# Feature matmuls of linear attention: two halves of 64 partitions in place of one contraction over 128

**Profiler page.** The page is one execution under the profiler, slowest core; times in us unless marked ns, Lnnn a source line. Parts: engine busy times, 40 slices in busy tenths (PEclk is TensorE's granted clock), DMA queues, the critical chain, the costliest instruction groups (busy, mean ns, idle before and its releaser), DMA issues.

```text
span 336.1 us, 10388 instructions
## 1 busy us (share of the span) xinstructions
PE 303.3 (90%) x4080; PEld 260.7 (78%) x4080; DVE 241.4 (72%) x621; ACT 184.7 (55%) x411; POOL 101.2 (30%) x173
## 2 busy tenths in 40 slices
PE   5463876899999999999999999999999999999992
PEld 4341644667988899889987999799979988899991
DVE  5526675498857877777878686867787799577863
ACT  2352547874775664655663675466556552573340
POOL 7222051214222322252224321523043233133331
PEclk9695698999999999999999999999999999999997
DMA  7688042740123021402140123002100210000000
GB/s 258 232 235 280 14 127 76 224 128 2 31 68 104 2 54 33 125 2 52 38 125 2 32 54 99 33 8 66 57 11 4 53 34 2 2 2 18 2 16 14
DMA packets 14210, 22.84 MB, mean 68 GB/s; under 512 B 2321, under 2 KB 10577, under 8 KB 14161
## 3 DMA queue, kind: packets, MB, share of 16 engines
q1 hardware_dynamic: 13138, 21.27, 21.3%
q10 hardware_dynamic: 1024, 0.92, 0.9%
HBM read 16.60 MB, written 0.92 MB: 52 GB/s over the span
## 4 chain that ended last, share of the span: by engine, by line
PE 81%; DVE 8%; issue 4%; ACT 3%; POOL 2%; DMA 1%; POOLq 0%; ACTq 0%; SPq 0%; DVEq 0%
PE pu L582 21%; PE pd L600 12%; PE ps L519 6%; PE ppv L507 6%; PE ps L487 5%; PE pa L390 5%; PE pa L410 4%; PE pa L417 3%; DVE mx L849 3%; PE pa L462 3%; PE pa L428 3%; PE pa L439 2%; PE ppv L546 2%; PE ps L496 2%; PE pa L399 2%
## 5 line engine op out<-in xcount | busy, mean ns | idle before, releaser
L849 DVE TENSOR_REDUCE mx<-ps 112x1 f32<-112x375 f32 x128 | 65.4, 540 | 16.2 <-PE ps L487 16.0
L1049 POOL TENSOR_TENSOR hd_l<-hd,hd_h 128x224 f16<-128x224 f32 x64 | 40.0, 629 | 108.6 <-ACT hd_h L738 104.8
L582 PE MATMUL pu<-x2h,wex_l 128*128 128x112 f16 x512 | 67.1, 213 | 0.4 <-DVE hd L955 0.4
L582 PE MATMUL pu<-x2h,wex_h 128*128 128x112 f16 x512 | 67.0, 213 | 0.0
L582 PE MATMUL pu<-x2l,wex_h 128*128 128x112 f16 x512 | 67.0, 213 | 0.0
L695 ACT ACTIVATE pr<-ps 125x448 f32<-125x448 f32 x96 | 48.6, 543 | 19.0 <-PE ps L519 16.0
L582 PEld LDWEIGHTS pu<-x2h,wex_l 128*128 128x128 f16 x512 | 41.4, 98 | 4.3 <-issue 1.6
L935 DVE SCALAR_TENSOR_TENSOR acc<-pd,gate,acc 112x256 f32<-112x256 f32 x56 | 26.9, 481 | 21.4 <-PE pd L600 21.1
L727 ACT ACTIVATE th<-pu 128x224 f32<-128x224 f32 x64 | 22.9, 357 | 33.6 <-PE pu L582 32.6
L487 PE MATMUL ps<-kp,qp 128*112 128x375 f16 x128 | 37.8, 342 | 2.7 <-ACT qp L679 1.2
L582 PEld LDWEIGHTS pu<-x2h,wex_h 128*128 128x128 f16 x512 | 37.6, 98 | 0.0
(11 more groups left out here) (124 smaller groups left out, 585.2 us busy)
## 6 DMA issues: line engine op xcount, KB each, us to landing
wex<-in_w_experts SPq DMA_DIRECT2D x8, 768.0 KB, 5.5
vx<-in_ctx_rows SPq DMA_DIRECT2D x8, 408.0 KB, 3.2
kc<-in_ctx_cols SPq DMA_DIRECT2D x8, 375.0 KB, 4.3
kp<-kc_h SPq DMA_DIRECT2D x64, 46.9 KB, 2.0
x_both_in<-in_x_both SPq DMA_DIRECT2D x8, 240.0 KB, 3.6
kp<-kc_l SPq DMA_DIRECT2D x32, 46.9 KB, 2.4
out<-yo ACTq DMA_DIRECT2D x8, 112.0 KB, 1.9
tail_in<-in_w_tail SPq DMA_DIRECT2D x1, 776.0 KB, 7.2
```

The source lines that it names most:

```text
L582: mm = nc.tensor.matmul(pu[e % 2][:, m * T:(m + 1) * T], ws[:, e, c:c + 128], xs[:, p, k], start=(n == 0), stop=(n == 3 * KT - 1))
L849: nc.vector.tensor_reduce(mx[:, h:h + 1], psc[h % 2][0:T, 0:S2], AX_X, ALU.max).then_inc(max_ready.sem, 1)
L1049: nc.gpsimd.tensor_tensor(hd_l[:, e % NH], hd[:, e % 2], hd_h[:, e % NH], ALU.subtract).then_inc(hd_low.sem, 1)
```

**Old kernel.**

| what | value |
|---|---|
| median of 3 runs | 339.49 us (335.36 to 341.07) |
| profiled execution | 337.9 us, span in the trace 336.1 us |
| busy: PE, PEld, DVE, ACT, POOL | 303.3, 260.7, 241.4, 184.7, 101.2 us |
| chain of waits, by engine | PE 81%, DVE 8%, issue 4%, ACT 3%, POOL 2%, DMA 1% |
| TensorE clock granted, mean | 0.959 of full speed (lower at the start) |

**Computes.**

```python
def feature_map(x, orf):
    m, d_k = orf.shape
    proj = x @ orf.T / d_k ** 0.25
    norm = jnp.sum(x * x, axis=-1, keepdims=True) / (2.0 * math.sqrt(d_k))
    return (jnp.exp(proj - norm) + EPS) / math.sqrt(m)

q = feature_map(split(x @ Wq.T + bq), orf)
k = feature_map(split(x @ Wk.T + bk), orf)
v = split(x @ Wv.T + bv)
kv = jnp.einsum('nlm,nld->nmd', k, v)
ksum = jnp.sum(k, axis=1)
buf = jnp.concatenate([kv, ksum[..., None]], axis=-1)
out = jnp.einsum('nlm,nmd->nld', q, buf)
out = out[..., :-1] / out[..., -1:]
```

**Change tried.**

`qk` is laid out anew: each half of 64 partitions holds 32 rows of values and 32 rows of their squares, for two heads. A matmul contracts one half of 64 partitions; two matmuls, one on each half, write to the two PSUM banks. VectorE adds the bias and writes the values of all 128 partitions twice, once for each of two orders of heads, and ScalarE then overwrites the rows that are to be squares, by four square instructions of 32 partitions each. ScalarE's four copies with bias are gone. The order of heads in `kf` and `qf` changes, and their readers index it through `features_of`.

```diff
--- before.py
+++ after.py
@@ -36,7 +36,7 @@
 
 VALUE_PARTS = (KT * D, D)
 TAIL_PARTS = (KT * D, D, KT * D, D, KT * E)
-SMALL_PARTS = (2 * KT, 4 * M, 128, 2 + E + 1)
+SMALL_PARTS = (2 * KT, 2 * 2 * M, 128, 2 + E + 1)
 
 
 UPS = [f"up_{half}{e}" for e in range(E) for half in "ab"]
@@ -403,20 +403,29 @@
                 if b == 0:
                     pe.wait_ge(consts_in, 16)
                 pe.wait_ge(squares.sem, squares.at(b))
-                for i in range(2):
-                    if i == 1:
-                        pe.wait_ge(v_ready.sem, v_ready.at(b))
-                    for t in (2 * i, 2 * i + 1):
-                        mm = nc.tensor.matmul(pa[i][0:T, (t % 2) * 256:(t % 2) * 256 + 256], qk[:, 1, t], orf,
-                                              start=True, stop=True)
-                    mm.then_inc(kf_mm.sem, 1)
+                pe.wait_ge(v_ready.sem, v_ready.at(b))
+                for s in range(4):
+                    for r in range(2):
+                        rows = slice(64 * r, 64 * r + 64)
+                        mm = nc.tensor.matmul(pa[r][0:T, s * 2 * M:(s + 1) * 2 * M], qk[rows, 1, s],
+                                              orf[rows, s % 2 * 2 * M:(s % 2 + 1) * 2 * M], start=True, stop=True)
+                        if s == 3:
+                            mm.then_inc(kf_mm.sem, 1)
 
             def a_q_features(b, p):
-                for u in range(2):
-                    pe.wait_ge(kf_exp.sem, kf_exp.at(b, u + 1))
-                    mm = nc.tensor.matmul(pa[u][:, 0:4 * T], orf[:, u * 128:u * 128 + 128],
-                                          qk[:, 0].rearrange("p t n -> p (t n)"), start=True, stop=True)
-                    mm.then_inc(qf_mm.sem, 1)
+                for o in range(2):
+                    for r in range(2):
+                        if o == 0:
+                            pe.wait_ge(kf_exp.sem, kf_exp.at(b, r + 1))
+                        rows = slice(64 * r, 64 * r + 64)
+                        mm = nc.tensor.matmul(pa[r][:, o * 2 * T:(o + 1) * 2 * T], orf[rows, o * 2 * M:(o + 1) * 2 * M],
+                                              qk[rows, 0].rearrange("p (c o) t -> p o c t", o=2)[:, o], start=True, stop=True)
+                        if o == 1:
+                            mm.then_inc(qf_mm.sem, 1)
+
+            def features_of(pair):
+
+                return pair % 4 // 2 * 4 + pair // 4 * 2 + pair % 2
 
             def a_kv(b, p):
                 if b == 0:
@@ -425,7 +434,8 @@
                 pe.wait_ge(qf_exp.sem, qf_exp.at(b, 1))
                 for h in range(H):
                     r, c = 64 * (h % 2), h * V1
-                    mm = nc.tensor.matmul(pa[0][r:r + 64, c:c + V1], kf[0:T, h * M:(h + 1) * M], v1[:, h],
+                    f = features_of(h // 2) * 2 * M + h % 2 * M
+                    mm = nc.tensor.matmul(pa[0][r:r + 64, c:c + V1], kf[0:T, f:f + M], v1[:, h],
                                           start=True, stop=True)
                 mm.then_inc(kv_mm.sem, 1)
 
@@ -436,7 +446,7 @@
                 pe.wait_ge(qf_ready.sem, qf_ready.at(b))
                 for j in range(PAIRS):
                     r, c = 64 * (j % 2), j // 2
-                    mm = nc.tensor.matmul(pa[1][r:r + 64, c * T:(c + 1) * T], bd[:, j], qf[:, j % 2, j // 2],
+                    mm = nc.tensor.matmul(pa[1][r:r + 64, c * T:(c + 1) * T], bd[:, j], qf[:, features_of(j) // 4, (j % 2) * 2 + j // 4],
                                           start=True, stop=True)
                 mm.then_inc(ao_mm.sem, 1)
 
@@ -619,17 +629,14 @@
         def _(act):
             def a_qk(b, p):
 
-                act.wait_ge(qk_mm.sem, qk_mm.at(b))
                 act.wait_ge(qf_mm.sem, qf_mm.back(b))
-                for n in range(2):
-                    for c in range(KT):
-                        col = n * KT + c
-                        last = nc.scalar.activation(qk[0:64, n, 2 * c + 1], pa[0][64:128, col * T:(col + 1) * T],
-                                                    ACT.Identity, bias=bqk[64:128, col:col + 1])
-                last.then_inc(qk_ready.sem, 1)
-                act.wait_ge(qk_ready.sem, qk_ready.at(b))
-                nc.scalar.activation(qk[64:128].rearrange("p n t m -> p (n t m)"), qk[0:64].rearrange("p n t m -> p (n t m)"),
-                                     ACT.Square).then_inc(squares.sem, 1)
+                both = qk[:].rearrange("p n (c o) t -> p o (n c) t", o=2)
+                for o in range(2):
+                    act.wait_ge(qk_ready.sem, qk_ready.at(b, o + 1))
+                    for r in (0, 64):
+                        data, sq = r + 32 * o, r + 32 - 32 * o
+                        last = nc.scalar.activation(both[sq:sq + 32, o], both[data:data + 32, o], ACT.Square)
+                last.then_inc(squares.sem, 1)
 
             def a_high(b, p):
 
@@ -782,9 +789,10 @@
 
                 dve.wait_ge(qk_mm.sem, qk_mm.at(b))
                 dve.wait_ge(qf_mm.sem, qf_mm.back(b))
-                dst = qk[0:64].rearrange("p n (c w) t -> p (n c) w t", w=2)
-                nc.vector.tensor_tensor(dst[:, :, 0], pa[0][0:64, 0:4 * T].rearrange("p (c t) -> p c t", c=4),
-                                        bqk[0:64].unsqueeze(2).to_broadcast([64, 4, T]), ALU.add).then_inc(qk_ready.sem, 1)
+                src = pa[0][:, 0:4 * T].rearrange("p (c t) -> p c t", c=4)
+                for o in range(2):
+                    nc.vector.tensor_tensor(qk[:].rearrange("p n (c o) t -> p o (n c) t", o=2)[:, o], src,
+                                            bqk.unsqueeze(2).to_broadcast([128, 4, T]), ALU.add).then_inc(qk_ready.sem, 1)
 
             def a_v(b, p):
                 if b == 0:
@@ -1087,10 +1095,13 @@
     def every_token(v):
         return np.broadcast_to(v, (128, D))
 
-    orf_rows = np.zeros((128, 4, M), np.float32)
-    for h in range(4):
-        orf_rows[h * DH:(h + 1) * DH, h] = f["L0_attn_orf"].T
-        orf_rows[64 + h * DH:64 + (h + 1) * DH, h] = -0.25
+    orf_rows = np.zeros((128, 2, 2, M), np.float32)
+    for r in (0, 64):
+        for o in range(2):
+            for h in range(2):
+                data, sq = r + 32 * o + h * DH, r + 32 - 32 * o + h * DH
+                orf_rows[data:data + DH, o, h] = f["L0_attn_orf"].T
+                orf_rows[sq:sq + DH, o, h] = -0.25
     picks = np.zeros((128, 2 + E + 1), np.float32)
     for p in range(128):
         picks[p, 0] = p >= 96 or p % 32 < DH
```

**After the run.** Change in run time: +2.2%.

The changed kernel takes 345.38 us (median of 4 runs, 344.65 to 345.96) against 338.66 us before (4 runs, 335.36 to 341.07): a ratio of 1.0221, with a 95% interval of 1.0176 to 1.0266. It is slower by 6.7 us. In the profiled executions the span went from 336.1 to 342.9 us.

A forecast was written before the change was run, and what follows sets the result against it. The prediction took TensorE as the limit (81% of the chain of waits). Saving 1.4 us per sequence gives 11 us for 8; 70% arriving, about 8 us, gave 331.5 us, range 326 to 338 us.

The forecast's parts named there:

- 11 us saved on TensorE over 8 sequences: In the k and q feature matmuls, halved contractions run in pairs were to save TensorE about 11 us in all.
- The pairs on the two halves of the array run side by side: In the feature matmuls, paired row halves were assumed to overlap as column halves do, taking about 0.61 of the time.
- 1.4 us per sequence: Feature matmul saving taken per sequence; at the 0.61 factor k saves 0.67 us and q 0.59, at a full half 0.87 and 0.75.
- 70% of it arrives: Of the 11 us saved on TensorE, about 8 us was expected to reach the kernel's time.
- wait for the maxima: TensorE would at times wait for VectorE's maxima, VectorE being busy 7.78 of 9.90 us from 173.7 to 183.6 us.
- the exponential of k: After the k feature matmuls, this exponential waits for all of them; no separate size was given.
- ScalarE's work stays much the same: In preparing qk, four 0.34 us copies and a 0.95 us square become four squares, each about half of 0.95 us.
- it comes later does not matter in the steady state: ScalarE's later squares were to cost nothing in the steady state, covered by TensorE's other work; no size given.
- the halves run one after the other: In the feature matmuls, no TensorE saving, twice the weight loads and extra VectorE work: about 342 us; slower given 0.05.

**Why the prediction was wrong.**

The forecast was 331.5 us (326 to 338), with 11 us saved on TensorE over 8 sequences, of which 70% would arrive; measured were 345.38 us against 338.66.

**The main cause** is the new preparation of `qk`, the tile of values and squares that the feature matmuls read. One square of 0.95 us over 64 partitions became four of 0.57 us over 32 partitions, one behind the other, and VectorE writes twice. The first k features start at 14.54 and not 13.14 us, as TensorE waits for the squares. The fourth sequence lost another 1.05 us; there the last to come were the values `v`, behind VectorE's second write, 0.35 us after the squares. A preparation of the same length put on the kernel before, with the old matmuls and with ScalarE's copies kept, cost 4.9 us (344.21 us, ratio 1.0144, 1.0072 to 1.0216), what it does to the clock included.

**The second part is the clock.** Longer waits and shorter matmuls left TensorE at 1.2 GHz for 44 of the first 80 us, against 24 before. With matmuls that nobody reads in its waits, so that the clock was nearly level, the changed kernel's span was 334.2 us and that of the kernel before, filled likewise, 330.3: of the 6.8 us between the spans, 3.9 stayed and 2.9 went with the clock (4.6 and 2.1 of the 6.7 us between the medians). The two parts overlap, since the late start is itself one of the waits in which the clock falls. With the preparation alone and the matmuls of before, the first 80 us had about 31 us at half clock; with the whole change but TensorE's work put back, about 27. So 13 to 17 of the 20 us more at half clock came with the shorter matmuls, by an estimate from these clocks; what each share cost in time was not told apart.

Point by point:

- *The pairs on the two halves of the array run side by side, an assumption from the split by columns:* right. The k features of a sequence went from 1.73 to 1.06 us, the q features from 1.50 to 1.01, and with full contractions of the same columns k took 1.75 us. The forecast took 1.4 us per sequence, and 1.16 was measured. The Trainium skill ("TensorE: Matmul & The Clock Gate", Part 3: Packing small matmuls — row/col tiling) says that matmuls on different tiles of the array run concurrently, and gives 3.07 times for four tiles by rows; the traces here agree in kind, with 1.63 and 1.49 times for two.
- *70% of it arrives, as TensorE will at times wait for the maxima and for the exponential of k:* wrong. Of 1.16 us per sequence 0.1 arrived (a period of 35.70 us in place of 35.79). The maxima took 0.39 us, as feared. The exponential of k cost nothing in the steady part. What the forecast missed is the exponential of q: before, the first bank was ready one matmul ahead of the second, and the second (0.75 us) covered its exponential (0.53 us), which the state matmuls (keys by values) wait for. Side by side, both banks come ready together, and TensorE waits 0.67 us. That this wait costs time is read from the chain; moving the state matmuls behind other work did not win it back (350.58 us), as that work waits for VectorE.
- *ScalarE's work stays much the same, and that it comes later does not matter in the steady state, where other work of TensorE covers it:* this is the step that failed. The first half is right as a sum (four squares of 0.57 us are 2.3 us, against 1.4 + 0.95 before; the forecast took about half of 0.95 for each) and wrong as a path: the four copies ran beside VectorE's work, and the squares come behind it. The second half holds for the steady part alone. The first four sequences were left out of the sum, and there the kernel lost 7.3 us, the preparation being the main cause.
- *The clock* of the kernel before was known (0.959 of full speed in the mean, lower at the start) and stood in no term of the sum. The lag grew from 1.5 us at the first read of the state to 6.1 us at the third sequence's start, in part by the clock: with the clock nearly level it was 3.2 us there.
- *The way to a slower kernel was that the halves run one after the other:* they do not. It came out slower by another way.

**What to carry to other kernels.**

A saving on the busiest engine is worth what the next wait leaves of it: ask of each removed microsecond what it used to cover, here the exponential of the first bank while the second was filled. Add up a preparation as a path and not as a sum, and once more for the start of the kernel, where no other work covers it. Where the first stretch of a kernel leaves TensorE waiting, its clock is part of the price: 12 matmuls of 512 columns and 23 of 128, whose result nobody reads, made the kernel before faster at a ratio of 0.9833 (0.9775 to 0.9892).

**What was not expected of the hardware.**

- A square of 448 columns over 32 partitions took 0.57 us on ScalarE, one of 896 columns over 64 partitions 0.95 us: a quarter of the elements for six tenths of the time. An exponential of 448 columns over 128 partitions took 0.54 us. So in these rows the time goes with the columns, beside a part that stays, and not with the partitions; that one of the functions differs was not told apart.
- Work that nobody needs made both kernels faster: 14 matmuls of 512 columns in TensorE's first waits took 6.4 us off the changed kernel (345.38 to 339.03 us), and 12 took 5.5 us off the kernel before (338.46 to 333.00 us). The granted clock from 8 to 40 us went from 0.55 to 0.84 and from 0.68 to 0.95.
